# Side products of an attention and expert kernel written as four column tiles

## What was changed

A helper writes a product as four, each with 32 of the 128 columns of the stationary operand, into 32 of the 128 partitions of the output, with the same moving operand. It is used for the keys, queries, shared gate and up, routed up and down, y and output products. Transpositions (`turn`, `mix`, those in `down`), the gates and the ranks stay plain, and the placing of the side tasks is the same.

```diff
@@ -956,6 +956,12 @@
                                             probs[:, (4 * q + g) % RING, :], start=c == 0, stop=c == KEY_CHUNKS - 1)
                 last.then_inc(pv_done, 1)
 
+            def in_columns(dst, weights, moving, start=True, stop=True):
+
+                for g in range(4):
+                    last = nc.tensor.matmul(dst[32 * g:32 * g + 32, :], weights[:, 32 * g:32 * g + 32], moving, start=start, stop=stop)
+                return last
+
             def side_matmuls(task):
                 kind, use = task[0], USE[task]
                 pe.wait_ge(side_read, use)
@@ -969,7 +975,7 @@
                 elif kind in ("keys", "query"):
                     _, b, h = task
                     at = b * TOKENS + h * BANK
-                    nc.tensor.matmul(side, (wk if kind == "keys" else wq)[:, :], xn_t[:, at:at + BANK], start=True, stop=True).then_inc(side_written, 1)
+                    in_columns(side, (wk if kind == "keys" else wq)[:, :], xn_t[:, at:at + BANK]).then_inc(side_written, 1)
                 elif kind == "rank":
                     pe.wait_ge(chosen, 1)
                     pe.wait_ge(consts, 1)
@@ -980,22 +986,22 @@
                     _, b, c, s, q = task
                     pe.wait_ge(late_weights_in, 5 * 16)
                     at = b * TOKENS + c * BANK + q * UNIT
-                    nc.tensor.matmul(side[:, 0:UNIT], wg[:, s, :], xn_t[:, at:at + UNIT], start=True, stop=True)
-                    nc.tensor.matmul(side[:, UNIT:], wu[:, s, :], xn_t[:, at:at + UNIT], start=True, stop=True).then_inc(side_written, 1)
+                    in_columns(side[:, 0:UNIT], wg[:, s, :], xn_t[:, at:at + UNIT])
+                    in_columns(side[:, UNIT:], wu[:, s, :], xn_t[:, at:at + UNIT]).then_inc(side_written, 1)
                 elif kind == "up":
                     n = task[1]
                     e = n // UNITS_PER
                     pe.wait_ge(routed_w_in[e % 3], 3 * 16 * (e // 3 + 1))
                     for k in range(2):
-                        last = nc.tensor.matmul(side[:, k * UNIT:(k + 1) * UNIT], routed_w[:, e % 3, k, :],
-                                                down_turn[:, (n + 1) % 2, UNIT:2 * UNIT], start=True, stop=True)
+                        last = in_columns(side[:, k * UNIT:(k + 1) * UNIT], routed_w[:, e % 3, k, :],
+                                          down_turn[:, (n + 1) % 2, UNIT:2 * UNIT])
                     last.then_inc(side_written, 1)
                 elif kind == "down":
                     n = task[1]
                     if n >= 0:
                         for t in range(2):
-                            last = nc.tensor.matmul(side[:, t * P:(t + 1) * P], routed_hid[:, n % 2, t * P:(t + 1) * P],
-                                                    routed_w[:, (n // UNITS_PER) % 3, 2, :], start=True, stop=True)
+                            last = in_columns(side[:, t * P:(t + 1) * P], routed_hid[:, n % 2, t * P:(t + 1) * P],
+                                              routed_w[:, (n // UNITS_PER) % 3, 2, :])
                     if n + 1 < ROUTED_UNITS:
                         e, at = divmod(n + 1, UNITS_PER)
                         pe.wait_ge(tokens_in[e % 2], 16 * (e // 2 + 1))
@@ -1005,8 +1011,8 @@
                 elif kind == "y":
                     for a in range(4):
                         for s in range(SHARED):
-                            last = nc.tensor.matmul(side[:, a * P:(a + 1) * P], hid[:, task[2], s, a * P:(a + 1) * P], wd[:, s, :],
-                                                    start=s == 0, stop=s == SHARED - 1)
+                            last = in_columns(side[:, a * P:(a + 1) * P], hid[:, task[2], s, a * P:(a + 1) * P], wd[:, s, :],
+                                              start=s == 0, stop=s == SHARED - 1)
                     last.then_inc(side_written, 1)
                 elif kind == "norm":
                     b = task[1]
@@ -1032,7 +1038,7 @@
                     _, b, a = task
                     pair = b * 4 + a
                     for c in range(2):
-                        last = nc.tensor.matmul(side[:, c * P:(c + 1) * P], ao_t[:, pair % 2, c * P:(c + 1) * P], wo[:, :], start=True, stop=True)
+                        last = in_columns(side[:, c * P:(c + 1) * P], ao_t[:, pair % 2, c * P:(c + 1) * P], wo[:, :])
                     last.then_inc(side_written, 1)
 
             pe.wait_ge(k_taken, 2)
```

## The program it belongs to

```python
xn = layernorm(x)                                # x: (4, 1024, 128) f32
q = (xn @ Wq.T + bq) * 8 ** -0.5                 # 16 heads of 8
k, v = split(xn @ Wkv.T + bkv)                   # one key/value head of 8, shared by all 16
probs = softmax(q_head @ k.T)                    # per batch 16 * 1024 rows x 1024 keys
attn = (probs @ v) @ Wo.T + bo
# experts: softmax gate, top 2 of 8, capacity 1280 tokens for each expert
y = sum over 2 of w_e * (silu(xn @ We_gate.T) * (xn @ We_up.T)) @ We_down.T
sh = silu(xn @ Ws_gate.T) * (xn @ Ws_up.T) @ Ws_down.T     # 2 shared experts of 128
out = x + attn + y + sh
```

## Baseline

| | |
|---|---|
| median of 3 runs | 609.48 us |
| profiled execution | 611.23 us, its span 609.5 us |
| mean granted TensorE clock | 0.978 |
| PE (TensorE products) busy | 557.0 us (91%), 3988 products |
| PEld (weight loads) busy | 212.8 us (35%), 3988 loads |
| ACT (ScalarE) busy | 516.2 us (85%) |
| DVE (VectorE) busy | 257.3 us (42%) |
| POOL (GpSimd) busy | 154.7 us (25%) |

### Profiler output for the unedited kernel

The page is one execution under the profiler, slowest core; times in us unless marked ns, Lnnn a source line. Parts: engine busy times, 40 slices in busy tenths (PEclk is TensorE's granted clock), DMA queues, the critical chain, the costliest instruction groups (busy, mean ns, idle before and its releaser), DMA issues. The chain is left out here.

```text
span 609.5 us, 10624 instructions
## 1 busy us (share of the span) xinstructions
PE 557.0 (91%) x3988; PEld 212.8 (35%) x3988; DVE 257.3 (42%) x641; ACT 516.2 (85%) x592; POOL 154.7 (25%) x174
## 2 busy tenths in 40 slices
PE   3599897999999999989999999999999999899992
PEld 2234232443444332333333333333343334233331
DVE  4973579333332435433223333632423332244443
ACT  2487776898888998989989998899999998899980
POOL 2200232777773000200000000200000000777773
PEclk9799998999999999999999999999999999999996
DMA  5398220942113000532020212332000000222332
GB/s 143 78 258 240 65 59 19 173 66 55 52 50 101 1 27 2 141 97 74 19 75 26 71 31 60 80 98 70 18 9 19 10 18 15 57 79 79 79 78 55
DMA packets 66774, 41.85 MB, mean 69 GB/s; under 512 B 15648, under 2 KB 62496, under 8 KB 66720
## 3 DMA queue, kind: packets, MB, share of 16 engines
q1 hardware_dynamic: 61808, 32.52, 20.9%
q0 software_dynamic: 4096, 8.40, 5.2%
q10 hardware_dynamic: 816, 0.21, 0.2%
HBM read 15.88 MB, written 16.84 MB: 54 GB/s over the span
## 5 line engine op out<-in xcount | busy, mean ns | idle before, releaser
L500 ACT ACTIVATE probs<-ps 128x1024 f32<-128x1024 f32 x512 | 491.2, 1032 | 51.5 <-PE ps L940 44.0
L955 PE MATMUL ps<-probs,v_sb 128*32 128x512 f32 x2048 | 276.1, 611 | 3.8 <-DVE o_turned L673 3.8
L940 PE MATMUL ps<-queries,keys 32*128 32x512 f32 x1024 | 131.6, 503 | 17.9 <-DVE keys L572 4.0
L940 PEld LDWEIGHTS ps<-queries,keys 32*128 32x128 f32 x1024 | 49.7, 184 | 194.3 <-ACT probs L500 166.9
L468 POOL DMA_INDIRECT xs<-results_dram,info x64 | 61.6, 962 | 148.1 <-issue 148.1
L685 DVE SCALAR_TENSOR_TENSOR gated<-tanh_sb,ps 128x256 f32<-128x256 f32 x72 | 30.3, 421 | 151.0 <-ACT tanh_sb L509 150.1
L455 POOL DMA_INDIRECT slots_dram<-xs,slot_idx x64 | 62.8, 981 | 30.5 <-issue 19.2
L955 PEld LDWEIGHTS ps<-probs,v_sb 128*32 128x32 f32 x2048 | 40.8, 108 | 68.6 <-issue 44.5
L441 POOL TENSOR_TENSOR q_sq<-q_rows 128x1024 bf16<-128x1024 f32 x4 | 8.1, 2027 | 207.7 <-DVE q_rows L730 193.1
L761 DVE COPY down_turn<-ps 128x512 f32<-128x512 f32 x39 | 27.0, 691 | 58.1 <-PE ps L1003 52.6
L990 PE MATMUL ps<-down_turn,routed_w 128*128 128x256 f32 x160 | 45.2, 405 | 1.5 <-DVE down_turn L761 1.5
(11 more groups left out here) (138 smaller groups left out, 321.5 us busy)
## 6 DMA issues: line engine op xcount, KB each, us to landing
slots_dram<-zeros SPq DMA_DIRECT2D x1, 5120.0 KB, 18.9
xs<-slots_dram SPq DMA_DIRECT2D x8, 640.0 KB, 5.0
results_dram<-down_turn SPq DMA_DIRECT2D x40, 128.0 KB, 1.8
queries<-q_high SPq DMA_DIRECT2D x30, 128.0 KB, 2.6
queries<-q_low SPq DMA_DIRECT2D x30, 128.0 KB, 2.7
base<-x SPq DMA_DIRECT2D x64, 32.0 KB, 1.9
out<-out_sb SPq DMA_DIRECT2D x32, 64.0 KB
xs<-x SPq DMA_DIRECT2D x3, 512.0 KB, 5.4
```

Of the source, the lines that this page charges most:

```text
L500: nc.scalar.activation(probs[:, to:to + 2, :], ps[:, s:s + 2, :], ACT.Exp, bias=-SHIFT).then_inc(exp_done, 1)
L940: last = nc.tensor.matmul(ps[:, (4 * u + g) % SCORE_BANKS, :], keys[rows, b % 2, c * P:(c + 1) * P], queries[rows, pair % 8, half * BANK:( ...
L955: last = nc.tensor.matmul(ps[32 * g:32 * g + 32, O_BANK, :], v_sb[:, b * TILES + c, :], probs[:, (4 * q + g) % RING, :], start=c == 0, sto ...
```

## A guess before measuring

The prediction took TensorE and ScalarE to share the limit: 21 us saved in 108 side tasks, about 4 lost in the downs, and of the 17 left ScalarE lets 10 or so through, giving 599 us, range 588 to 608.

## Measured

Change in run time: -2.3%.

The changed kernel takes 596.25 us (median of 4 runs, 595.92 to 596.43) against 609.86 us of the kernel before on the same chip (4 runs, 609.39 to 612.4). The ratio is 0.9768 with a 95% interval of 0.974 to 0.9796, 13.6 us less.

What follows compares the result with a forecast made beforehand.

Steps and rivals of the forecast that it cites:

- The 17 us that it left to TensorE: Side tasks on TensorE: 21 us saved over 108 tasks, about 4 us lost in the down tasks, 17 us left.
- the 7 us that it took off for ScalarE: Whole kernel: of 17 us saved on TensorE, ScalarE's two activations a period let only 10 or so through.
- A side task saves 0.2 us: Side tasks beside the weighing on TensorE: 0.88 us in its tiling, 0.1 more saved per dropped tiling change, about 0.2 each.
- Four times the instructions are no load: Instruction issue on TensorE: seems to keep up with four times the instructions, at 128 columns too.
- The prediction's way to a slower kernel: Sequencer or weight loads can't sustain 128-column products: 34 us more on TensorE, about 625 us; slower given 0.13.
- The down tasks lose 4 us: The 40 down tasks keep plain transpositions, gain one tiling change between scores and weighing: about 4 us lost in all.
- TensorE and ScalarE bound the kernel to its end: TensorE and ScalarE share the limit where the change acts; all 108 tasks, output included, count at 0.2 us, 21 us.
- all 108 tasks: Side tasks counted as saving 0.2 us each: 40 up, 32 shared, 8 y, 12 keys and queries, 16 output; 21 us.
- ScalarE lets 10 of 17 us through: Two ScalarE activations a period at 0.96 us each soon bind, so 10 or so of TensorE's 17 us comes through.

## Afterwards

### Why the prediction was right, and where it was not

The prediction said 599 us with a range of 588 to 608, and 596.25 us was measured, against 609.86 of the kernel before. The main cause it named is the one that the runs show: a side product written as four column tiles of 32 has the tiling of the weighing (probabilities times values) that it stands next to, and each task with its neighbour then holds TensorE about 0.2 us less, 18.4 us in the 92 tasks ahead of the last routed result. Three other terms were off, and part of the nearness is luck. The 17 us that it left to TensorE are near the 17.9 that were shed in that stretch only because 3.5 us too many taken off for the down tasks offset 3.2 us of outputs that count for nothing. And the 7 us that it took off for ScalarE were not lost there.

**A side task saves 0.2 us: right, in size and reason.** Measured from start to start, up, shared, key and query tasks went from 1.06 to 0.89 us between scores and weighing, and from 2.06 to 1.86 us together with a weighing ahead of them. The reason is the tiling of the neighbour. In the changed kernel the first weight loads of a task start a median of 0.42 us before its first product, while the weighing is still at work; in the kernel before they start with it. Written as two column tiles of 64 instead of four of 32, the same products took 1.01 us, their loads again started with the task, the weighing ahead of them went back from 0.88 to 1.00, and the kernel took 611.39 us, a ratio of 1.0015 to the one before (0.9987 to 1.0044). The 0.05 us a task that two tiles still saved were eaten by the down tasks, 0.96 us each in place of 0.86. The Trainium skill, "TensorEngine Tiling (Array Packing)", section "Key Properties", says that a change of tiling mode drains TensorE, while tiles of one mode run by themselves; the trace agrees, with 0.11 to 0.12 us less on a weighing that is followed by its own mode. Why a task saves another 0.05 to 0.08 us of its own wasn't isolated.

**Four times the instructions are no load: right.** The prediction's way to a slower kernel was that issue or weight loads couldn't keep up in products of 128 columns. It took "eight loads and products in 0.22 us" from sums of squares; its rows show four such products in 0.11 us once, of 256 columns in bf16, and other products 0.33 us behind the first, so this was thin evidence. It held: an output task's 16 column-tiled records (8 products of two records each) take 0.46 us ahead of the weighing and a y task's 64 take 1.77, 28 to 29 ns for each. The Trainium skill, "TensorE: Matmul & The Clock Gate", section "Wait — 56ns, not 53.3ns?", has a least distance of about 25 ns between starts however few columns stream. These 28 ns lie just above it; whether narrower products would meet it no run here shows.

**The down tasks lose 4 us: wrong, 0.5.** Their transpositions stay plain. Between scores and weighing, where one change of tiling is added, a down task grew by 0.08 us (0.86 to 0.94), not by 0.2. Behind a weighing it shrank by 0.06 with it (1.86 to 1.80). Over 20 of each that is 0.5 us. With the down products alone put back the kernel took 597.44 us, in runs of 594.9 to 599.9 and not the 592 that a cost of 4 us would give; a step of 0.5 us can't be seen in that scatter.

**TensorE and ScalarE bound the kernel to its end: wrong behind the last routed task.** The prediction counted all 108 tasks. From the last routed result on, GpSimd fetches the routed rows in 64 gathers, one every 1.27 us, and the end is 89.8 to 91.1 us behind the first of them in every run with 64 gathers, with first gathers from 492.0 to 519.5 us. With the output products alone put back the kernel took 596.2 us, so the 3.2 us saved in the outputs are worth nothing. With 32 gathers it took 588.6 us, TensorE's and ScalarE's work unchanged. The stage wasn't looked at in the rows of the prediction, which end at 500 us. ScalarE is close behind as a limit: in the changed kernel it ran without a break for the last 52.68 us of its activations, so without the gathers the outputs' saving would have met it next.

**ScalarE lets 10 of 17 us through: wrong, in size and in the engine.** Ahead of the gathers TensorE sheds 17.9 us (18.4 less the 0.5 of the downs) and the last routed result is stored 15.5 us earlier. ScalarE held none of it back: TensorE's waits for it in this stretch are 3.3 us before and 3.3 after. What took part of the saving back are TensorE's waits for VectorE, 13.0 us before and 15.6 after. Why these grew was not isolated. The limit that the prediction named is real but lies further on: with one of two products left out of the shared and up tasks, 31 us more off TensorE, the kernel took 584.96 us, 11.3 less, TensorE's waits for ScalarE rose from 3.3 to 19.7 us, and ScalarE ran for stretches without idle (busy 96.84 of 100 us from 300 to 400).

The sum as it should have been: 92 tasks, 18.4 us, less 0.5 for the downs and 2.6 for longer waits on VectorE, and a tail that doesn't change. That is 15.3 us, as between the two profiled spans; but 0.7 us of those were there before the first scores, so the working is good to half a microsecond or so, no more. Between the medians it is 13.6 us, as the profiled execution of the kernel before was a long one.

### What to carry to other kernels

When one engine alternates between products of different shapes, look at the starts around each change of shape: here a task that took its neighbour's tiling gained 0.2 us with the same columns streamed, and one that was tiled in another way, in halves, gained 0.05. Whether the next group's weight loads start before the last one is done tells the two apart. Before summing savings over a kernel, ask at which event each stage's end hangs: a chain of transfers in the last stage can cut the count of tasks that matter (92 of 108 here) and hide behind engines that are over 90% busy. What the next limit would leave of a larger saving is not what it leaves of a small one: of 17.9 us 13.6 came through by the medians (76%), of the next 31 us 11.3 (36%). And an engine that is busy 91 to 93% of the time need not be what holds a saving back: read who waits for whom, before and after.

### What the runs showed of the hardware beyond that

Four column tiles that share one moving operand of f32 run together as well as four with operands of their own: the weighing's 8 passes of 512 columns and an up task's 16 passes of 256, the same columns in all, both hold TensorE 0.88 to 0.89 us when the next products have their tiling.

A wait of TensorE can cost more than its length. With the down products put back, a wait of 3.50 us ended at 257.09, and the granted clock was 0.73 from 255 to 260 us. In the changed kernel's last stage it fell right behind a wait of 1.81 us too (at 518.51), as the windows around it show (clock third from the end):

```profile
516.00:520.00 4.00, 2.00 (x16) 0.67 (x16) 2.77 (x8) 2.89 (x4) 3.09 (x4) 0.92 0.32 81
520.00:524.00 4.00, 4.00 (x38) 1.43 (x38) 1.99 (x6) 2.12 (x3) 3.09 (x4) 0.65 0.28 73
524.00:528.00 4.00, 3.81 (x46) 1.33 (x42) 1.17 (x4) 4.00 (x5) 2.95 (x4) 1.00 0.31 83
```

TensorE was busy 2.00 of 4 us, then ran partly at half clock, 1.2 of 2.4 GHz: a weighing that started at 520.95 handed over after 1.71 us, not 0.88. Not every wait does this, as behind one of 2.12 us at 253.96 the clock stayed at 1.00. It cost nothing at the end, as the gathers went on meanwhile: the attention's lead over the kernel before fell from 16.0 to 13.9 us there and was back at 15.8 at its last activation, and the first-gather-to-end time stayed at 90.2.
